# Softmax tiles of a causal attention turned by VectorE 32x32 blocks and DMAs of block rows instead of by TensorE

### What is the reference?

```python
# _L1_attn_ref(xn): t = 2048, 16 heads of 128
q = (x @ Wq + bq).reshape(b, h, t, dh)
...
logits = jnp.einsum('bhtd,bhds->bhts', q, k) * scale
mask = jnp.triu(jnp.full((t, t), -jnp.inf, dtype=x.dtype), k=1)
weights = jax.nn.softmax(logits + mask, axis=-1)
out = jnp.einsum('bhts,bhsd->bhtd', weights, v)
...
# _L1_ffn_ref(xn)
scores = jax.nn.softmax(xt @ Wg.T, axis=-1)      # router, top 4 of 16 experts from 2 of 4 groups
...
h = silu(xt @ W1[e].T) * (xt @ W3[e].T); y = sum_e combine[:, e] * (h @ W2[e].T)
x = x + _L1_attn_ref(xn, ...) + _L1_ffn_ref(xn, ...)
```

### What does the change do?

TensorE's transposes of the softmax tiles are gone. VectorE turns each 32x32 block of a step in two instructions (`turn`), in an order in which each block row lies together; 16 DMAs of 32 partitions x 512 columns move the block rows to their partitions (`turned_in`). ScalarE rounds the landed tiles to the high part, GpSimd subtracts for the low part. The buffer of exps, the turned buffer `tt` and the landed buffer (two of the three staging buffers) are single; high and low parts have two sets. The two banks that the transposes used join the scores: three bank pairs in a ring, and scores run two steps ahead of the values. The router's logits stand ahead of the second step's scores. Of the weights, the first two loads go elsewhere and the other three that were staged come after the last step; eight heads rather than three stand ahead of the last step's values.

```diff
+    RG = P // ZB
+    PR = 3
+    CST = 6
+    G0_STEPS = HJ + 2
...
+        PT_AT = (0, 3 * QW)
+        pt = [[w[:, a:a + NT * P] for a in PT_AT] for w in (wh, wl)]
+        pr, tt = [qp[:, k, :] for k in range(2)]
+        xT, xn, qk = (xTh, xTl), (xnh, xnl), (qkh, qkl)
...
-        def flat(a, b):
-            return ps[:, 0:TC, :].rearrange("p a b -> p (a b)")[:, a:b]
+        def flat(i, a, b):
+            q = a // PAIR
+            bank = (2 * i + q) % PR * 2
+            return ps[:, bank:bank + 2, :].rearrange("p a b -> p (a b)")[:, a - q * PAIR:b - q * PAIR]
 
         def exps(i, end):
 
             return cumx[i] + sum(a < end for _, a, _ in PIECES[i])
 
-        def turned(c):
-            return 4 + c % 2
+        def pt_rows(x, i, g):
+            return pt[x][i % 2].rearrange("p (t g r) -> p g t r", g=RG, r=ZB)[:, g]
+
+        def landed(g):
+            return estg[:, 0:2, :].rearrange("p s c -> p (s c)")[:, g * CH:(g + 1) * CH]
+
+        def landed_tiles(g):
+            return landed(g).rearrange("p (t r) -> p t r", r=ZB)
...
-                for k in range(STAGED + EARLY):
+                def turned_in(i):
+
+                    sp.wait_ge(tt_rdy, 2 * i + 2)
+                    if i:
+
+                        sp.wait_ge(pt_lo, RG * i)
+                    for g in range(RG):
+                        for j in range(RG):
+                            sp.dma_start(landed(g)[j * ZB:(j + 1) * ZB], tt[g * ZB:(g + 1) * ZB, j * CH:(j + 1) * CH]).then_inc(pt_in[g], 16)
+
+                weights_in(0)
+                for i in range(N):
+                    turned_in(i)
...
+                sp.wait_ge(pt_lo, RG * N)
+                for k in range(EARLY, EARLY + STAGED):
                     weights_in(k)
-
-                sp.wait_ge(cT_rdy, 1)
-                sp.dma_start(ctab, cT[0:E + 1, :]).then_inc(ct_out, 16)
                 sp.wait_ge(ct_out, 16)
+                sp.wait_ge(w_lo, EARLY)
                 for u in range(CSLOTS):
                     combine_in(u)
-                for k in range(STAGED + EARLY, 2 * NW + 2 * STAGED):
+                for k in range(EARLY + STAGED, 2 * NW):
+                    weights_in(k)
+
+                for g in range(RG):
+                    sp.wait_ge(pt_in[g], 16 * RG * N)
+                for k in range(2 * NW, 2 * NW + 2 * STAGED):
...
                 def scores(i, c):
-                    if i:
-
-                        pe.wait_ge(ex_rdy, exps(i - 1, (c // 2 + 1) * PAIR))
+                    p = 2 * i + c // 2
+                    if c % 2 == 0 and p >= PR:
+
+                        pe.wait_ge(ex_rdy, exps((p - PR) // 2, ((p - PR) % 2 + 1) * PAIR))
...
-                def turn(i, c):
-                    pe.wait_ge(ex_rdy, exps(i, (c + 1) * CH))
-                    if (i, c) == (0, 1):
-                        pe.wait_ge(mx_set, 1)
-                    if (i, c) == (TABLE, 1):
-                        pe.wait_ge(cT_rdy, 1)
-                    if i * TC + c >= 2:
-                        pe.wait_ge(pt_lo, i * TC + c - 1)
-                    for k in range(TC):
-                        t = c * TC + k
-                        e = nc.tensor.transpose(ps[:, turned(c), k * P:(k + 1) * P], pr[i % 2][:, t * P:(t + 1) * P], ident[:])
-                    e.then_inc(pT_ps, 1)
-
-                def values(i, c):
-                    pe.wait_ge(pt_lo, i * TC + c + 1)
+                def values(i, half):
+                    if half == 0:
+                        pe.wait_ge(pt_hi, RG * (i + 1))
+                        pe.wait_ge(pt_lo, RG * (i + 1))
                     for u, j, g, at in STEP_SECS[i]:
-                        for t in range(max(at, c * TC), min(at + j + 1, (c + 1) * TC)):
+                        for t in range(max(at, half * 2 * TC), min(at + j + 1, (half + 1) * 2 * TC)):
+                            if t == at and u == 1:
+                                pe.wait_ge(mx_set, 1)
                             if t == at and u >= 2:
                                 pe.wait_ge(oT_lo, u - 1)
                             for k, (a, b) in enumerate(PARTS):
-                                e = nc.tensor.matmul(ps[:, 6 + u % 2, 0:D], pt[a][:, t, :], xn[b][:, t - at, :], start=t == at and k == 0,
+                                e = nc.tensor.matmul(ps[:, 6 + u % 2, 0:D], pt[a][i % 2][:, t * P:(t + 1) * P], xn[b][:, t - at, :], start=t == at and k == 0,
...
+                logits()
+                for c in range(TC):
+                    scores(1, c)
                 for i in range(N):
-                    if i + 1 < N:
-                        scores(i + 1, 0)
-                        scores(i + 1, 1)
-                    if i == 0:
-                        logits()
+                    if i + 2 < N:
+                        scores(i + 2, 0)
+                        scores(i + 2, 1)
+                    if i:
+                        values(i - 1, 1)
+                    if i + 2 < N:
+                        scores(i + 2, 2)
                     if i == TABLE:
                         combine_turn()
-                    turn(i, 0)
-                    turn(i, 1)
                     if i:
                         for u, _, _, _ in STEP_SECS[i - 1]:
                             turn_out(u)
-                    if i + 1 < N:
-                        scores(i + 1, 2)
-                    turn(i, 2)
-                    turn(i, 3)
-                    if i + 1 < N:
-                        scores(i + 1, 3)
-                    else:
-
-                        for h in range(3):
+                    if i + 2 < N:
+                        scores(i + 2, 3)
+                    if i == N - 1:
+
+                        for h in range(NH // 2):
                             head(h)
-                    for c in range(TC):
-                        values(i, c)
-                head(3)
+                    values(i, 0)
+                values(N - 1, 1)
...
                 def exp(i, x):
                     k, a, b = PIECES[i][x]
                     act.wait_ge(nb_rdy, STEP_SECS[i][k][0] + 1)
+                    if i:
+
+                        act.wait_ge(tt_rdy, 2 * i - 1 + a // PAIR)
+                    nc.scalar.activation(pr[:, a:b], flat(i, a, b), ACT.Exp, bias=nb[:, i % 2, k:k + 1], scale=SCALE,
+                                         accum_out=rs[:, i, x:x + 1]).then_inc(ex_rdy, 1)
+
+                def hi(i, g):
+                    act.wait_ge(pt_in[g], 16 * RG * (i + 1))
                     if i >= 2:
 
-                        act.wait_ge(pT_ps, (i - 1) * TC)
-                    nc.scalar.activation(pr[i % 2][:, a:b], flat(a, b), ACT.Exp, bias=nb[:, i % 2, k:k + 1], scale=SCALE,
-                                         accum_out=rs[:, i, x:x + 1]).then_inc(ex_rdy, 1)
-
-                def hi(i, c):
-                    act.wait_ge(pT_ps, i * TC + c + 1)
-                    if i:
-                        act.wait_ge(pv_ps, last_sec[i - 1] + 1)
-                    nc.scalar.activation(pth[:, c * TC:(c + 1) * TC, :], ps[:, turned(c), :].rearrange("p (t x) -> p t x", x=P),
-                                         ACT.Copy).then_inc(pt_hi, 1)
+                        act.wait_ge(pv_ps, last_sec[i - 2] + 1)
+                    nc.scalar.activation(pt_rows(0, i, g), landed_tiles(g), ACT.Copy).then_inc(pt_hi, 1)
...
+                hi(0, 0)
+                hi(0, 1)
+                for i in range(N):
+                    hi(i, 2)
+                    hi(i, 3)
...
+                    if i:
+                        for u, _, _, _ in STEP_SECS[i - 1]:
+                            out_normed(u)
                     if i == TABLE:
                         act.wait_ge(cT_ps, 1)
-                        nc.scalar.activation(cT[:], ps[:, CT, 0:OWN], ACT.Copy).then_inc(cT_rdy, 1)
-                    hi(i, 0)
-                    hi(i, 1)
+                        nc.scalar.activation(cT[:], ps[:, CT, D:D + OWN], ACT.Copy).then_inc(cT_rdy, 1)
+                    if i == N - 2:
+                        for k in range(EARLY):
+                            weights_hi(k)
                     if i:
                         for u, j, g, _ in STEP_SECS[i - 1]:
                             out_hi(u, j, g)
-                    hi(i, 2)
-                    hi(i, 3)
                     if i + 1 < N:
-                        for x in range(len(PIECES[i + 1])):
-                            exp(i + 1, x)
-                    else:
-
-                        for h in range(3):
-                            head_hi(h)
-                    if 1 <= i <= EARLY:
-                        weights_hi(i - 1)
-                    for u, _, _, _ in STEP_SECS[i]:
-                        out_normed(u)
-                weights_hi(EARLY)
+                        hi(i + 1, 0)
+                    if i + 2 < N:
+                        for x in range(len(PIECES[i + 2])):
+                            exp(i + 2, x)
+                    if i + 1 < N:
```

(164 more changed lines are left out.)

30 lines of the change are left out of this document (18 added, 12 removed).

### Where does the old version spend its time?

How to read it: one execution, slowest core, us unless ns; L and a number is a source line. 1 busy time by engine, 2 the same in 40 slices (tenths; PEclk the granted TensorE clock), 3 DMA queues, 4 the chain that set the end, 5 groups by cost and what they waited for, 6 DMA issues and landing times.

```text
span 651.6 us, 9693 instructions; the slowest of 8 cores (639.3 to 651.6 us)
## 1 busy us (share of the span) xinstructions
PE 569.7 (87%) x3702; PEld 511.4 (78%) x3702; DVE 409.9 (63%) x703; ACT 311.0 (48%) x570; POOL 189.0 (29%) x92
## 2 busy tenths in 40 slices
PE   4693998898899685868799999999999999998876
PEld 2572986787788475857599999998999998998876
DVE  3569589679778699485425554445443336328987
ACT  2574382472473233467335544434445436564543
POOL 1165346037028026265201100000000000486663
PEclk9695999899899688989989999999999999999999
DMA  8520000000000000410401100000001000356672
GB/s 175 148 90 17 1 1 0 1 2 0 2 1 0 1 1 5 120 43 1 115 4 29 37 2 1 1 2 0 3 0 35 1 1 2 67 202 168 193 192 71
DMA packets 15456, 28.20 MB, mean 43 GB/s; under 512 B 2465, under 2 KB 9266, under 8 KB 15410
## 3 DMA queue, kind: packets, MB, share of 16 engines
q1 hardware_dynamic: 15410, 27.58, 15.8%
HBM read 27.03 MB, written 0.28 MB: 42 GB/s over the span
## 4 chain that ended last, share of the span: by engine, by line
PE 39%; DVE 4%; DMA 4%; issue 2%; ACT 2%; SPq 1%; DVEq 0%; ACTq 0%
PE ps L1436 15%; PE ps L1405 14%; PE ps L1426 5%; DVE qp L1904 3%; DMA qp<-in_wexp 3%; PE ps L1481 2%; PE ps L1495 2%; DMA tie<-in_tie 1%; PE ps L1444 1%; DVE qp L1899 1%; ACT w0h L1620 1%; PE ps L1455 0%; ACT qp L1630 0%; ACT qkh L1636 0%; SPq L1368 0%
## 5 line engine op out<-in xcount | busy, mean ns | idle before, releaser
L1712 POOL TENSOR_TENSOR w0l<-estg,w0h 128x768 fp32r<-128x768 f32 (+1 forms) x19 | 40.2, 2131 | 240.7 <-ACT w0h L1620 240.6
L1719 DVE TENSOR_REDUCE mx<-ps 128x1 f32<-128x1024 f32 (+7 forms) x48 | 42.5, 909 | 105.9 <-PE ps L1405 100.3
L1436 PE MATMUL ps<-w0h 128*128 128x256 f32 x272 | 78.2, 288 | 0.0
L1436 PE MATMUL ps<-w0h,w0l 128*128 128x256 f32 x272 | 76.9, 283 | 0.0
L1436 PE MATMUL ps<-w0l,w0h 128*128 128x256 f32 x272 | 76.9, 283 | 0.0
L302 PE MATMUL ps<-xh,w0h 128*128 128x512 f32 x128 | 52.7, 412 | 20.4 <-DVE hh L718 15.0
L1593 ACT ACTIVATE w0h<-ps 128x512 fp32r<-128x512 f32 x68 | 37.3, 596 | 64.4 <-PE ps L1426 64.3
L1405 PE MATMUL ps<-xTh,qkh 128*128 128x512 f32 (+2 forms) x158 | 62.0, 393 | 0.4 <-PEq L976 0.4
L1586 ACT ACTIVATE qp<-ps,nb 128x1024 f32<-128x1024 f32 (+7 forms) x48 | 41.1, 864 | 40.4 <-DVE nb L1729 33.5
L1405 PE MATMUL ps<-xTl,qkh 128*128 128x512 f32 (+2 forms) x158 | 57.9, 366 | 0.0
L1405 PE MATMUL ps<-xTh,qkl 128*128 128x512 f32 (+2 forms) x158 | 57.8, 366 | 0.0
(11 more groups left out here) (284 smaller groups left out, 1659.8 us busy)
## 6 DMA issues: line engine op xcount, KB each, us to landing
qp<-in_wexp SPq DMA_DIRECT2D x13, 384.0 KB, 5.3
estg<-in_wexp SPq DMA_DIRECT2D x12, 384.0 KB, 4.8
qp<-in_w SPq DMA_DIRECT2D x7, 512.0 KB, 3.7
qp<-in_wk SPq DMA_DIRECT2D x4, 512.0 KB, 6.5
estg<-in_wv SPq DMA_DIRECT2D x4, 512.0 KB, 10.0
estg<-in_wo SPq DMA_DIRECT2D x4, 512.0 KB, 5.0
acc<-in_x SPq DMA_DIRECT2D x3, 512.0 KB, 12.4
cst<-ctab SPq DMA_DIRECT2D x11, 128.0 KB, 3.8
```

The lines of the kernel that those rows point to most:

```text
L1436: e = nc.tensor.matmul(ps[:, 6 + u % 2, 0:D], pt[a][:, t, :], xn[b][:, t - at, :], start=t == at and k == 0, stop=t == at + j and k == 2)
L1712: nc.gpsimd.tensor_tensor(b, staged(k), a.bitcast(F32), ALU.subtract).then_inc(w_lo, 1)
L1719: nc.vector.tensor_reduce(mx[:, i % 2, x:x + 1], flat(a, b), AX.X, ALU.max).then_inc(mx_rdy, 1)
```

### How fast was the old version?

| what | value |
|---|---|
| device time, two executions | 650.13 and 693.78 us (median 671.95) |
| profiled execution: its own time; span of its slowest core | 653.56 us; 651.6 us |
| spans of the 8 cores | 639.3 to 651.6 us |
| granted TensorE clock, mean of the cores | 0.949 to 0.958 |
| PE, DVE, ACT, POOL busy over the span | 87%, 63%, 48%, 29% |
| 336 to 547 us (attention steps): PE, DVE, ACT, POOL busy | 210.9, 97.8, 96.1, 4.8 us of 211; clock 1.00; DMA 9 GB/s |
| 553 to 569 us: PE busy, DMA | 16.0 of 16 us, 53 GB/s |
| 569 to 581 us: PE busy, DMA | 12.0 of 12 us, 272 GB/s |
| 581 to 651 us (experts): PE, DVE busy, DMA | 57.2, 58.4 of 70 us, 149 GB/s |
| load of the tie table, issue to landing | 8.7 us |

### What was predicted before the run?

A loop outside TensorE was to bound each step at about 12.3 us; 16 steps give back 20 to 22 us, less 2.8 of idle and 3 in the tail, net 16: 635 us against 650.1, range 615 to 664.

### Did it help?

Slower: a run takes 5.9% more time than it did.

The changed kernel takes 689.2 us (median of 11 executions), the kernel before 650.8 us (median of 10). The ratio is 1.059, 95% interval 1.056 to 1.062: it is slower by 5.9%. The profiled execution took 688.4 us, with a span of 686.5 us on its slowest core, against 653.6 and 651.6 us before; the granted clock of the cores is 0.923 to 0.930, before 0.949 to 0.958.

The account below looks back on a forecast made before the run.

Parts of the forecast that it names:

- the 12.3 us that were forecast: Attention steps: each was to take about 12.3 us after the change, giving back 20 to 22 us over 16 steps.
- TensorE's saving of 1.76 us a step: TensorE in attention: removing 16 softmax-tile transposes takes 1.76 us off a 13.6 us step, leaving about 11.8.
- The loop of DMAs, put at 12.2 us: Outside TensorE, each step: issues 6.2, landing 2.7, ScalarE copy 0.55, GpSimd subtraction 1.2, backlog 1.5; 12.2 us before next DMAs.
- let the turns fit beside the loop: VectorE, each step: two turns, estimated at 1.23 us each, fit beside the DMA loop, as they replace four subtractions.
- The backlog behind the exps: GpSimd in the DMA loop: it waits behind the exps, about 1.5 us a step.
- TensorE's step as its work alone: TensorE in attention: it never rests from 334 to 559 us, so its work sets the time, 13.6 us a step.
- The start, forecast at 2.8 us: Second step's scores: the router's logits ahead of them wait on a late table, idling TensorE about 2.8 us.
- The tail, forecast at 3 us: After attention's last tile: three weight loads formerly staged during attention start only then, costing about 3 us.
- The forecast's strongest case for a slower kernel: DMA loop: half-speed turns and 0.5 us issues give 15.6 us a step, about 690 us; slower overall had chance 0.16.

### Why was the prediction wrong?

The prediction was 635 us, faster by 15 to 16; measured were 689 us, slower by 38.

**The main cause.** After the change a step of the attention can't be shorter than two loops, and both are longer than the 12.3 us that were forecast. One is TensorE's: 12.3 us of work and 2.0 us of waiting, ahead of the value matmuls, for VectorE's program to reach the subtraction that frees the next bank of PSUM, and behind that wait, in 6 of 13 steps, 1.4 us for a lower clock. The other is the way round TensorE: turn, sixteen DMA issues of 0.62 us, landing, 13.8 us at the least and 14.3 on average. Steps took 15.1 us on TensorE, against 13.9 before. Filling and emptying the longer pipeline cost another 20 us.

**TensorE's saving of 1.76 us a step: right.** With VectorE's low parts of the outputs moved ahead of the maxima and the 16 DMAs of a step replaced by 8 of twice the width (which leave out the movement across partitions), the steps took 12.2 us, measured between the same points as the 13.9 of before, and TensorE was busy 147.7 of 150 us.

**The loop of DMAs, put at 12.2 us: the price of an issue was mis-sized.** The sum took 0.39 us for each of 16 issues, from two loads of a table, and so 6.2 us. The changed kernel's issues of 32 partitions x 512 columns from SBUF to SBUF took 0.62 us each, 9.8 us for 16. The trace of the kernel before had that price: ahead of the attention, at 271.86 us, eight issues from SBUF to SBUF took 4.92 us. With 0.62 in place of 0.39 the forecast's own sum gives 15.9 us, more than the step of before. The other terms were near: the landing took 2.0 us, not 2.7, the turns 1.2 us each as estimated from a reduction, a subtraction on GpSimd 1.29 and not 1.2, a rounding on ScalarE 0.63 and not 0.55 (for which none of the rows named has a figure). The prediction also let the turns fit beside the loop, when they are a part of it: the turned buffer is single, so VectorE can't turn the next step before the last DMA has landed, and the turn (2.4), fifteen issues (9.2) and the last one's landing (2.0) take 13.8 us with 0.2 us of waits. The rounding and subtraction that it did count took 2.0 us beside the turn's 2.4. The backlog behind the exps that it allowed for was seen in four of 13 steps, where it held the issues up by 0.5 to 2.3 us more. With only VectorE's order mended, steps took 14.3 us and turn, issues and landing were the chain of waits, without a gap.

**A wait that the prediction did not have: VectorE's order.** It took TensorE's step as its work alone. In the changed program the maxima of the newest scores stand ahead of the low parts of the outputs, and TensorE's next values go into the bank that those subtractions read. It stood about 2 us in every step (1.6 to 2.6), and in 6 of 13 steps then ran its next 24 matmuls at 1.2 GHz for the greater part (4.5 us, not 3.1). The Trainium skill ("TensorE: Matmul & The Clock Gate", Part 1: The HAM clock gate) describes the low clock as the default state that activity releases; the trace agrees as far as it goes, with a granted clock of 0.63 behind a gap of 2.2 us and 1.00 before it, though other gaps of 2.0 us left it at 1.00. With 8 DMAs a step and this order kept, TensorE waited the same 24 us in 185, and steps stayed at 14.8 us.

**Neither miss alone explains the loss in the steps.** The two loops have nearly the same length, so mending one leaves the other. By the median span of the cores that kept a clock of 0.92 or more, mending VectorE's order alone brought 6.4 us, 8 DMAs in place of 16 alone 10.6, most of it at the start and the end, and both together 41.8: 641.2 us, below the 644.6 of the kernel before, though without the movement across partitions. With ScalarE's order behind the last step mended as well, the kernel took 644.7 us against 654.2 for the kernel before beside it. With the movement in place, VectorE's order mended and the 16 issues shared by SyncE and ScalarE, it was 659.1 us and 13.3 us a step. The DMAs' traffic is not a cause, as TensorE was busy 147.7 of 150 us at full clock beside more of it.

**The start, forecast at 2.8 us: the size and half of the reason were wrong.** TensorE did stand 4.65 us ahead of the router's logits, for a table that is loaded late and then for VectorE, whose first two turns stood ahead of the low part of the router's weights. But the values of the second step came 12.4 us later after the block's start than before (47.4 and 35.0 us). The first step's tiles have to pass turn, 16 DMAs, rounding and subtraction. The last of the DMAs was issued at 329.4 us and landed some 2 us later, ScalarE rounded the tiles only from 333.8 on, behind the exps of the second step, and the second step's DMAs may only be issued behind the last subtraction (339.6 us); the last is issued at 348.8 and lands at 350.9. With VectorE's order mended and 8 DMAs a step this stretch still took 45.0 us.

**The tail, forecast at 3 us: under-sized.** The last two steps took 8.0 us longer and the rest 2.6. Not the late weight loads in themselves but ScalarE's order made part of it: with the rounding of the first eight heads put ahead of that of the late weights, the last values began 6.3 us sooner behind the last turn, and the kernel took 684.6 us, not 689.2, a gain that the times alone barely show.

**The forecast's strongest case for a slower kernel gave 690 us, by terms that were half right, and its nearness is luck.** It had turn, issues and landing at 15.6 us a step, from turns at half speed (4.9 us) and issues of 0.5 us. The turns took 2.4, the issues 0.62 each; this loop was 13.8 to 14.3, and what brought the time near 690 was TensorE's idle time, its clock, and the start and the end.

What stays open: how much of the 10 us that the start still costs with VectorE's order mended and 8 DMAs a step could go with a second landed buffer, or with ScalarE's rounding ahead of the exps. Neither was tried.

### What carries over to other kernels?

- When work leaves TensorE for a way round over other engines and DMAs, sum that way as a loop through every single buffer in it (here turn, issues, landing), and price each issue by an issue of the same kind: a row of 16 issues of 0.62 us on one queue was the longest piece, longer than any transfer, and the trace of the kernel before had eight such issues in 4.92 us.
- An engine's program order is part of TensorE's path: what frees a buffer that TensorE needs next must not stand behind work that waits for what TensorE has just finished. Two waits of nearly the same length hide each other, so mend both before judging either (6.4 and 10.6 us alone, 41.8 together).
- A deeper pipeline is paid for at its start and its end: here about 20 us, where 13 steps of 1.8 us less, with both waits mended, win 23.

### What did the runs show of the hardware?

- A DMA issue from SBUF to SBUF took 0.62 us on SyncE, whether it moved 32 partitions x 512 or x 1024 columns, and 0.66 on ScalarE beside it; loads of the experts' weights (384 KB) took 0.37 in the kernel before. Two queues issued side by side, eight each in 5.0 and 5.3 us. Landing took 2.0 us for 64 KB and 2.4 for 128 KB.
- VectorE turned 128 x 1024 float32 in 32x32 blocks, with a strided view of both buffers, in 1.2 us, like a maximum over as many columns in PSUM.
- Gaps of 1.6 to 2.6 us on TensorE were followed by a mean granted clock of 0.62 to 0.66 over 4.5 us in 6 of 13 cases, and by 1.00 in the others.
